# Cross-attention and MoE: who multiplies the softmax reciprocals by 1024, ScalarE or GpSimd

**Trace summary.** How to read it: one execution, slowest core, us unless ns; L and a number is a source line. 1 busy time by engine, 2 the same in 40 slices (tenths; PEclk the granted TensorE clock), 3 DMA queues, 4 the chain that set the end, 5 groups by cost and what they waited for, 6 DMA issues and landing times.

```text
span 1439.9 us, 30591 instructions
## 1 busy us (share of the span) xinstructions
PE 1315.5 (91%) x12330; PEld 775.1 (54%) x12330; DVE 955.1 (66%) x1808; ACT 812.6 (56%) x1336; POOL 715.2 (50%) x717
## 2 busy tenths in 40 slices
PE   6458999989998999997849999999999999999996
PEld 3336777767676677764527444444444444444442
DVE  8678898889889787887775545444554545455421
ACT  4558888878998899987455514233251514334210
POOL 3187878777777678876423232242514223241301
PEclk9869999999999999999869999999999999999998
DMA  6147898978887786788433564565546455654401
GB/s 197 52 94 197 205 251 211 230 188 192 204 219 171 181 182 168 183 220 202 132 102 111 168 177 146 154 177 133 163 124 180 141 151 168 156 138 123 105 15 44
DMA packets 319575, 228.89 MB, mean 159 GB/s; under 512 B 253305, under 2 KB 253689, under 8 KB 319434
## 3 DMA queue, kind: packets, MB, share of 16 engines
q1 hardware_dynamic: 304074, 176.28, 49.4%
q0 software_dynamic: 15360, 50.66, 11.9%
HBM read 118.98 MB, written 50.86 MB: 118 GB/s over the span
## 4 chain that ended last, share of the span: by engine, by line
PE 72%; DVE 12%; POOL 7%; issue 4%; ACT 2%; SPq 2%; DMA 1%; DVEq 0%; POOLq 0%; ACTq 0%
PE ps L1213 23%; PE ps L1199 23%; PE ps L1099 8%; PE ps L1029 7%; PE ps L1080 3%; PE ps L1116 2%; POOL sd L542 2%; PE ps L1013 2%; PE ps L1052 1%; DVE x L1486 1%; POOL qT L524 1%; DVE sm L1464 1%; POOL ph L548 1%; PE ps L1002 1%; POOL oT L530 1%
## 5 line engine op out<-in xcount | busy, mean ns | idle before, releaser
L1199 PE MATMUL ps<-xT,w1s 128*128 128x512 f16 (+1 forms) x1632 | 336.5, 369 | 1.9 <-DVE xT L1729 1.5
L1213 PE MATMUL ps<-w2s,hT 128*128 128x512 f16 x1536 | 332.8, 379 | 0.0
L849 ACT ACTIVATE hT<-ps 128x512 f16<-128x512 f32 (+1 forms) x136 | 77.8, 572 | 356.0 <-PE ps L1199 356.0
L1199 PEld LDWEIGHTS ps<-xT,w1s 128*128 128x128 f16 x1632 | 160.6, 99 | 175.5 <-issue 1.9
L1213 PEld LDWEIGHTS ps<-w2s,hT 128*128 128x128 f16 x1536 | 150.2, 98 | 181.3
L593 POOL DMA_INDIRECT out_dram<-ys,idx x64 | 71.4, 1116 | 278.7 <-DVE ys L1769 274.5
L542 POOL TENSOR_TENSOR sd<-sd,rr 128x1232 f32<-128x1232 f32 x64 | 143.9, 2248 | 117.0 <-ACT rr L750 116.9
L1029 PE MATMUL ps<-xnT,wqh 128*128 128x256 f16 x1536 | 194.3, 278 | 5.7 <-ACT partq L732 5.5
L1099 PE MATMUL ps<-woh,oT 128*128 128x512 f16 x768 | 180.2, 384 | 3.7 <-POOL oT L530 3.7
L1759 DVE SCALAR_TENSOR_TENSOR hT<-ps,hT 128x512 f16<-128x512 f32 (+1 forms) x136 | 88.6, 658 | 138.5 <-ACT hT L849 138.4
L1769 DVE SCALAR_TENSOR_TENSOR ys<-ps,gs,og 128x512 f32<-128x512 f32 x64 | 48.1, 751 | 189.7 <-PE ps L1213 189.7
(11 more groups left out here) (206 smaller groups left out, 2012.4 us busy)
## 6 DMA issues: line engine op xcount, KB each, us to landing
xr<-x SPq DMA_DIRECT2D x64, 256.0 KB, 3.6
xrow_dram<-x SPq DMA_DIRECT2D x64, 256.0 KB, 3.7
out_dram<-x SPq DMA_DIRECT2D x64, 256.0 KB, 4.2
stage<-w1T SPq DMA_DIRECT2D x8, 2048.0 KB, 9.5
stage<-w2T SPq DMA_DIRECT2D x8, 2048.0 KB, 8.4
xt<-x SPq DMA_DIRECT2D x59, 256.0 KB, 3.2
xs<-x SPq DMA_DIRECT2D x56, 256.0 KB, 4.2
wqf<-wq SPq DMA_DIRECT2D x1, 1024.0 KB, 7.8
```

The costliest lines, as they stand in the source:

```text
L1199: ins = pe.matmul(hb[z][:, 0:wide], w1s[e % 2][:, a, k, ic * P:(ic + 1) * P], xT[:, 4 * b + k, cols], start=(k == 0 and i == 0), stop=(k = ...
L1213: ins = pe.matmul(yb[z][:, :], hT[:, a, k, s * P:(s + 1) * P], w2s[e % 2][:, b, k, :], start=(k == 0 and i == 0), stop=(k == 7 and i == 2))
```

**Old kernel.**

- time, median of 3 runs: 1442.85 us (1439.77 to 1443.17)
- the profiled execution: its time, its span: 1441.63 us, 1439.9 us
- busy over the span: PE, DVE, ACT, POOL: 91%, 66%, 56%, 50%
- POOL, normalisation (L542), 64 times: 2248 ns each
- POOL, low part of the weights (L548), 64 times: 2534 ns each
- ACT, multiplication of the reciprocals (L750), 64 times: median 204 ns each
- the chain that ended last, share of PE, DVE, POOL, ACT: 72%, 12%, 7%, 2%

**Computes.**

```python
# x: (4, 2048, 512), ctx_768: (4, 77, 384), 16 heads of 32
attn = jnp.einsum('bhqd,bhkd->bhqk', q, k) * scale
attn = jnp.clip(attn, -CLAMP, CLAMP)
attn = jax.nn.softmax(attn, axis=-1)
x = jnp.einsum('bhqk,bhkd->bqhd', attn, v).reshape(B, Nq, Cq)
return x @ Wo + bo
...
x = x + attention(_layernorm(x), ctx_768, ...)
x = x + ffn(_layernorm(x), ...)      # top 2 of 8 experts, capacity 1024 each
```

**Modification.** GpSimd multiplies the reciprocals by 1024 in front of the normalisation, in its own list, once VectorE has written them. ScalarE's instruction and its two calls are gone. The semaphore `rs` is now raised by GpSimd, and the normalisation still waits for it.

```diff
-FROM_ACT = ("kvf n1 hi kb0 xTh qf low e rs phi of x1T bend pick ex w1hi w2hi xn xhi hhi")
+FROM_ACT = ("kvf n1 hi kb0 xTh qf low e phi of x1T bend pick ex w1hi w2hi xn xhi hhi")
...
-FROM_POOL = "bor made vz allmax chain normp qlo olo pz pn plo n2p w1r w2r"
+FROM_POOL = "rs bor made vz allmax chain normp qlo olo pz pn plo n2p w1r w2r"
...
+                pool.wait_ge(S["r"], t + 1)
+                pool.tensor_scalar(rr[:, t % 2, :], rr[:, t % 2, :], PSC, None, ALU.mult).then_inc(S["rs"], 1)
                 pool.wait_ge(S["rs"], t + 1)
                 pool.tensor_tensor(heads(t), heads(t), rr[:, t % 2, :].unsqueeze(2).to_broadcast([P, HEADS, NKV]),
                                    ALU.mult).then_inc(S["pn"], 1)
...
-            def r_scale(t):
-                if 0 <= t < T:
-                    act.wait_ge(S["r"], t + 1)
-                    act.activation(rr[:, t % 2, :], rr[:, t % 2, :], ACT.Copy, scale=PSC).then_inc(S["rs"], 1)
...
                 s_exp(h + 6)
                 steps(ones, 1)
-                r_scale(h + 5)
                 q_hi(Q, 2 * part)
...
                 s_exp(h + 6)
-                r_scale(h + 5)
                 o_hi(G + 1, half)
```

**Predicted.** TensorE was taken to bound the kernel in undisturbed stretches, where nothing was expected. Elsewhere -3.0 and +1.4 us summed to -1.6 us on 1442.85 us, forecast 1441.3 us, range 1437.5 to 1446.5 us.

**Effect.** Change in run time: -0.24%.

The changed kernel took 1440.51 us in the median of 10 runs (1435.96 to 1441.86), the kernel before 1443.22 us in the median of 10 runs beside it (1439.77 to 1445.12). The ratio is 0.9976 with a 95% interval from 0.9967 to 0.9985: about 3.5 us faster, between 2 and 5. The profiled execution of the changed kernel is one of its fastest, 1436.3 us with a span of 1434.5 us, so the two traces differ by 5.4 us where the medians differ by 2.7 us.

A forecast was written before the change was run, and what follows sets the result against it.

The forecast's parts named there:

- two terms: Where TensorE has run dry and the chain goes over GpSimd: -3.0 us from sooner starts, +1.4 us from GpSimd's added instruction.
- In undisturbed stretches nothing, in either direction.: Attention stage, 235 to 280 us: GpSimd's idle near 9 us holds the added 0.28 us per tile; TensorE keeps its pace.
- A sooner start of the normalisation at four places, -3.0 us.: Where TensorE has run dry: GpSimd multiplies without awaiting ScalarE; two places gain 0.4 us, two with one-hot pairs 1.1 us.
- GpSimd's 0.28 us stands in the open five times, +1.4 us.: Where GpSimd goes straight from a low part into the next normalisation, the start included: added instruction and hand-over cost +1.4 us.
- The strongest way to the other side: GpSimd passes 0.28 us on in some 20 tiles, around disturbed places and last: 5.6 us, end 1448.5 us; chance of slower 0.15.

The follow-up runs named there:

- run 43: Not a label: the kernel before, unchanged, was run 43 times beside the experiments; 13 runs took 1441.2 us on average, the other 30 took 1443.3 us.

**Why the prediction was right in its time, and not in its terms.**

The prediction said 1441.3 us and within 0.3%, by two terms at the places where TensorE runs dry. The kernel took 1440.51 us with a ratio of 0.9976 (0.9967 to 0.9985). The time and the side were right, the terms were not: at those places the two came out at +0.4 us together and not at -1.6 us, and the gain came from two things that the prediction did not have. That the forecast lay 0.8 us from the measured time is luck.

The main cause of the gain is that the reciprocals no longer pass through ScalarE's list. With nobody multiplying them, GpSimd going straight from VectorE's reciprocals, and ScalarE given a dummy of the same work, the kernel took 0.9927 of the time before, 10.5 us less. GpSimd's own multiplication takes most of it back: putting it in costs 11.8 us beside the dummy and 4.5 us without it. The change is the difference of two effects that are each larger than itself. In the stretches with full clock, from tile 1 to tile 54 of 64, read off the starts of VectorE's residual additions, they are -9.4 us for the way past ScalarE, +6.1 us for GpSimd's multiplication and -1.3 us for ScalarE's 0.2 us of work per tile, together -4.5 us (rounded), which is what the changed kernel shows there. These three add up by the way they are formed; what checks them is that GpSimd's multiplication costs the same 6.1 us with ScalarE's work and without it.

Point by point, in that measure:

- "In undisturbed stretches nothing, in either direction." This step failed. It had been read from 235 to 280 us, where TensorE was busy for all 45.00 us. Later ScalarE also builds the one-hot tiles that route tokens to experts: from 380 to 440 us it was busy for 57.0 of 60 us and TensorE for 59.2, and TensorE's waits for ScalarE's copies of q came to 5.5 us over the kernel. Outside the places of the next points -2.6 us were gained, most of it 0.1 to 0.25 us in every second tile, about half by the work and half by the wait for the reciprocals that ScalarE is rid of: with the work back the gain from tile 1 to 54 shrank by 1.3 us, with the wait too by 1.6 us more. After the change those waits of TensorE came to 3.7 us. The run that put ScalarE's multiplication ahead of its two one-hot activations shows the same from the other side: the normalisation began 0.6 us sooner in the tiles with such a pair, but in others ScalarE now stood waiting for the reciprocals, in one for 0.94 us, TensorE then 0.36 us for ScalarE, and the kernel was 6 us slower.
- "A sooner start of the normalisation at four places, -3.0 us." The size was off. At 144, 218, 375 and 537 us in the kernel before, the way from the end of the reciprocal to the normalisation shrank from 0.73, 0.73, 1.04 and 1.03 us to 0.42 or 0.43 us: 0.3, 0.3, 0.6 and 0.6 us, 1.8 us in all, and not 3.0.
- "GpSimd's 0.28 us stands in the open five times, +1.4 us." The size was off here too. The instruction, put between two that had overlapped by 0.05 us, costs its 0.25 us and two hand-overs of 0.08 us: the low part and the normalisation started 2.95 us apart with it and 2.49 us without, 0.46 us. At four of the places the two terms together left 0.19, 0.24, -0.03 and -0.04 us, which is +0.4 us where the prediction had -1.6 us. The fifth place, at the start, lies in front of tile 1, where the clocks of the traces differ and no step can be read.
- What was missed just in front of those places: a tiny operation of VectorE is held until GpSimd's running operation ends, so a sooner normalisation lets VectorE go on sooner. The held operation took 1.36 us before and 0.63 us after in one place, 2.16 and 1.43 us in another, 0.73 us each. At two earlier places the durations shrank by 0.69 us (0.45 to 0.28 and 0.69 to 0.17) and by 0.15 us (0.78 to 0.63), and the residual additions behind them came sooner by as much. That is -2.3 us. With nobody multiplying and ScalarE's work kept, the operation took 0.28 and 1.08 us in the first two places, and the gain there rose to 1.07 and 1.08 us. The sum is 0.4 - 2.3 - 2.6 = -4.5 us.
- "The strongest way to the other side: the multiplication is paid in some 20 tiles, 5.6 us, and the kernel ends at 1448.5 us." The price came out right, 6.1 us with full clock, but by luck: it is paid at about ten places, near 0.8 us at each of four places where TensorE has run dry and GpSimd goes from a low part straight into the next normalisation, and 0.14 to 0.35 us at six tiles where VectorE is held longer, 5.0 us in all, and not by 0.28 us in 20 tiles. That nothing would stand against it was wrong.

The Trainium skill, in "GPSIMD Engine Reference", 1 Specifications, says that GpSimd shares its SBUF interfaces with VectorE and that they contend when VectorE's instruction is in a 2-port mode or has two SBUF inputs. The trace agrees that the two contend, by the ends of VectorE's operation within 0.03 us of those of GpSimd's normalisation; in which mode VectorE's operation ran, it does not show.

What stays open is how ScalarE's work counts in the timed runs. Putting it back cost 4.8 us with GpSimd's multiplication (ratio 1.0009 against 0.9976), went with 2.6 us less without it (0.9927 against 0.9945, of 5 and 6 runs, and the two intervals overlap, so this may be noise), and doubling it in the kernel before changed nothing (1.0001). With full clock the traces agree on a cost of 1.3, 1.3 and 2.1 us. What is left over lies in part where TensorE leaves a pause and the lower clock is held for a time that differs from trace to trace: over 460 to 480 us the granted clock was 0.83 in the kernel before, 0.91 in the changed one and 0.74 in the one with ScalarE's work back. The granted clocks of all runs say that both chance and the kernel's own timing have a part. The kernel before, run 43 times beside the experiments, had 0.962 to 0.969 over the whole span, and its 13 runs at 0.965 and above took 1441.2 us on average, the other 30 took 1443.3 us. The kernel with ScalarE's work back had 0.957 to 0.963 in 12 runs, 0.960 on average, against 0.963 for the changed kernel. How much of the 4.8 us that accounts for stays open.

**What to carry to other kernels.**

A tiny instruction costs by whose list it stands in: the way through ScalarE's list was worth 9 to 10 us here, the 0.2 us of work 1 to 2 us. Moving it to the engine that needs its result removes two waits on others, but it stands in the open wherever that engine runs back to back; better than moving it would be to have nobody do it, which took 0.55% off the time in the run that left the factor out. No run here shows a kernel that does so and still gives the right output. And a stretch in which TensorE is busy for 100% speaks only for itself: look at the fullest stretch of the engine that the change relieves.

**What the runs showed of the hardware.**

Two things I had not expected. A tiny operation of VectorE (128x8, f32) lasted 0.28 to 2.16 us, until GpSimd's running operation ended, and one of the same size (int32) 0.69 us beside GpSimd and 0.17 us without, so the duration of such an operation in a profile says more of GpSimd's timing than of its own work. And the lower clock level behind one and the same pause of TensorE was held for unequal times: over 460 to 480 us the granted clock was 0.83, 0.91 and 0.74 in kernels that differ by one tiny instruction per tile. One of the steps that this makes was 1.7 us, as large as the effects that were to be told apart.

The Trainium skill, in "GPSIMD Engine Reference", 2.1 Instruction dispatch, says that what waits on a Pool instruction's semaphore is released when its writes have landed, not when they are pushed. The trace fits that, without proving it: 0.08 us lie between the end of the multiplication (386.49 us) and the normalisation that waits for it (386.57 us), while a low part and a normalisation with no wait between them overlap by 0.05 us.
